# Second expert mixture in tiles of 256 slots, with weights stationary, tokens moving, and weights fetched per tile

**Trace summary.** The page is one execution under the profiler, slowest core; times in us unless marked ns, Lnnn a source line. Parts: engine busy times, 40 slices in busy tenths (PEclk is TensorE's granted clock), DMA queues, the critical chain, the costliest instruction groups (busy, mean ns, idle before and its releaser), DMA issues.

```text
span 1276.9 us, 26197 instructions
## 1 busy us (share of the span) xinstructions
PE 1078.3 (84%) x6722; PEld 757.6 (59%) x6748; DVE 706.6 (55%) x1607; ACT 786.4 (62%) x1838; POOL 493.4 (39%) x915
## 2 busy tenths in 40 slices
PE   3658799999999999999988999999356737999990
PEld 3524455555555555555535888888334536888880
DVE  7766566776666676677644444434488911111114
ACT  3426677877888787787764555555465504656553
POOL 4048773333333323333241333333314772333333
PEclk9879999999999999999989999999767977999995
DMA  9921100000000000000033111111530112211116
GB/s 201 171 47 43 34 32 1 2 0 0 0 0 0 0 0 0 0 0 0 2 132 86 46 45 43 45 44 36 171 115 27 49 51 60 54 49 45 52 33 197
DMA packets 70862, 61.04 MB, mean 48 GB/s; under 512 B 7980, under 2 KB 61264, under 8 KB 70803
## 3 DMA queue, kind: packets, MB, share of 16 engines
q1 hardware_dynamic: 61494, 43.06, 14.6%
q0 software_dynamic: 8640, 16.93, 4.1%
q10 hardware_dynamic: 672, 0.36, 0.1%
HBM read 31.83 MB, written 29.41 MB: 48 GB/s over the span
## 4 chain that ended last, share of the span: by engine, by line
PE 67%; POOL 10%; issue 6%; ACT 5%; SPq 4%; DVE 4%; DMA 3%; ACTq 0%; POOLq 0%
PE psum L1341 11%; PE psum L1225 10%; PE psum L1322 10%; PE psum L1282 10%; POOL sorted_rows L1464 8%; PE psum L1211 5%; PE psum L1133 5%; PE psum L1135 4%; PE psum L1134 4%; PE psum L1305 3%; ACT pT L1040 2%; ACT kz L1008 2%; SPq L434 2%; PE psum L1285 2%; SPq L427 2%
## 5 line engine op out<-in xcount | busy, mean ns | idle before, releaser
L729 DVE TENSOR_REDUCE mpart<-psum 128x4 f32<-128x512 f32 x576 | 364.1, 686 | 176.4 <-PE psum L1285 98.3
L1040 ACT ACTIVATE pT<-psum 128x512 f32<-128x512 f32 (+3 forms) x768 | 338.6, 499 | 130.0 <-PE psum L1341 123.0
L1341 PE MATMUL psum<-qm,kz 128*128 128x512 f32 (+2 forms) x768 | 289.4, 406 | 9.7 <-ACT pT L1040 8.6
L1541 POOL TENSOR_SCALAR_AFFINE_SELECT pT<-pT 128x128 f32<-128x128 f32 x512 | 150.3, 304 | 336.3 <-ACT pT L1040 330.8
L1282 PE MATMUL psum<-kz,qs 128*128 128x512 f32 x576 | 236.2, 426 | 15.0 <-ACT qs L1011 11.8
L1488 POOL DMA_INDIRECT expert_rows<-yo,destf x142 | 137.8, 970 | 281.8 <-ACT yo L939 171.3
L1341 PEld LDWEIGHTS psum<-qm,kz 128*128 128x128 f32 x768 | 140.4, 191 | 75.9 <-ACT pT L1040 58.1
L1322 PE MATMUL psum<-pT,Vs 128*32 128x512 f32 (+3 forms) x1536 | 164.4, 500 | 14.6 <-POOL pT L1541 14.5
L1282 PEld LDWEIGHTS psum<-kz,qs 128*128 128x128 f32 x576 | 107.9, 190 | 111.2 <-DVE mpart L729 79.6
L634 DVE TENSOR_TENSOR gl<-psum,gh 128x128 fp32r<-128x128 f32 x142 | 41.4, 292 | 229.0 <-ACT gh L914 229.0
L1464 POOL DMA_INDIRECT sorted_rows<-rows,slot_i x128 | 129.6, 1012 | 74.9 <-issue 36.2
(11 more groups left out here) (213 smaller groups left out, 1653.6 us busy)
## 6 DMA issues: line engine op xcount, KB each, us to landing
sorted_rows<-pad_rows SPq DMA_DIRECT2D x2, 4615.0 KB, 42.2
xg<-sorted_rows SPq DMA_DIRECT2D x142, 65.0 KB, 1.8
yback<-expert_rows SPq DMA_DIRECT2D x16, 512.0 KB, 7.4
wst<-in_W SPq DMA_DIRECT2D x4, 1024.0 KB, 6.3
expert_rows<-yo,destf POOLq DMA_INDIRECT x142, 2.2
xres<-in_x SPq DMA_DIRECT2D x4, 512.0 KB, 8.7
sorted_rows<-rows,slot_i POOLq DMA_INDIRECT x128, 2.3
vraw<-in_w SPq DMA_DIRECT2D x1, 2048.0 KB, 11.7
```

Source lines behind the costliest of these rows:

```text
L729: nc.vector.reduce_max(mpart[:, :, i, jt], psum[:, bank, :].rearrange("p (j k) -> p j k", j=HPG), AX).then_inc(sem("ring_vec"), 1)
L1040: nc.scalar.activation(pT[:, (g % 4) * HPG + j, 0:width], psum[:, bank, skip:skip + width], ACT.Exp, scale=HD ** -0.5).then_inc(sem("exp_d ...
L1341: nc.tensor.matmul(psum[:, 4 + (NB * n + u) % SCORES, 0:width + skip], kz[n % 2][:, j, jt * P:(jt + 1) * P], qm[n % 2][:, q0 - skip:q0 + w ...
L1541: nc.gpsimd.affine_select(out=blk, in_=blk, compare_op=ALU.is_ge, fill=0.0, base=0, pattern=[[1, P]], channel_multiplier=-1).then_inc(sem( ...
```

**Old kernel.**

- time, median of 3: 1279.91 us (1278.62 to 1280.37)
- span of the profiled execution: 1276.9 us
- TensorE busy: 1078.3 us (84%)
- ScalarE busy: 786.4 us (62%)
- VectorE busy: 706.6 us (55%)
- GpSimd busy: 493.4 us (39%)
- chain that ended last, by engine: PE 67%, POOL 10%, issue 6%, ACT 5%

**Computes.**

```python
logits = flat @ gate_w + gate_b
probs = jax.nn.softmax(logits, axis=-1)
top_p, top_i = jax.lax.top_k(probs, TOP_K)          # TOP_K = 2
...
for e in range(E):                                   # E = 8, D = 128, F = 512
    h = jax.nn.gelu(flat @ w1[e] + b1[e], approximate=False)
    y = h @ w2[e] + b2[e]
    out = out + comb[:, e:e + 1] * y
```

**Modification.** In the second mixture a tile has 256 slots (39 tiles, 78 half tiles). For each tile SyncE fetches its expert's w1 by DMA, three tiles ahead, and ScalarE and VectorE split it beside the rows. The weights are now the stationary operand and 256 tokens move, so h comes out transposed, with its bias b1 given per partition to the GELU. The activation's transposes and their copy, the bias product for b1, and the split of all first weights ahead of the stage are gone. VectorE instead of ScalarE copies y out. The first mixture's work is as it was.

```diff
+PAIR = 2 * P
+PAIR_TILES = TOPK * TOKENS // PAIR + EXPERTS - 1
+SUB_TILES = 2 * PAIR_TILES
...
+        def pair_loads(sp):
...
+                if s >= 3:
+                    sp.wait_ge(sem("pwl_ready"), s - 2)
+                sp.dma_start(praw[s % 3][:], w1[bass.ds(held[s % 8], 1), :, :].rearrange(
+                    "o d f -> d (o f)")).then_inc(sem(f"row_in_{4 + s % 3}"), 16)
...
+                sp.dma_start(px[:, s % 4], xs[1][s * PAIR:(s + 1) * PAIR, :].rearrange(
+                    "(a p) r -> p a r", p=P)).then_inc(sem(f"row_in_{s % 4}"), 16)
...
+        def pair_vector(v):
+            for s in range(PAIR_TILES + 2):
+                if s < PAIR_TILES:
...
+                    nc.vector.tensor_tensor(pgl[:, s % 2, :], psum[:, 7 * (s % 2), 0:PAIR],
+                                            pgh[:, s % 2, :].bitcast(F32), ALU.subtract).then_inc(
+                                                sem("pgl_ready"), 1)
+                    v.wait_ge(sem("pwh_ready"), s + 1)
+                    nc.vector.tensor_tensor(pwl[:, s % 2, :], praw[s % 3][:], pwh[:, s % 2, :].bitcast(F32),
+                                            ALU.subtract).then_inc(sem("pwl_ready"), 1)
...
+                    nc.vector.tensor_copy(pyo[:, o:o + 2, :],
+                                          psum[:, 5 + t % 2, 0:2 * D].rearrange("p (a d) -> p a d", a=2)).then_inc(
+                                              sem("pyo_ready"), 1)
...
-            v.wait_ge(sem("v_hi"), 1)
-            nc.vector.tensor_tensor(V1l[:], vraw[:], V1h[:].bitcast(F32), ALU.subtract).then_inc(sem("v_split"), 1)
...
+        def pair_scalar(a):
...
+                    nc.scalar.copy(pgh[:, s % 2, :], psum[:, 7 * (s % 2), 0:PAIR]).then_inc(sem("pgh_ready"), 1)
+                    a.wait_ge(sem(f"row_in_{4 + s % 3}"), 16 * (s // 3 + 1) + rows_in(4 + s % 3))
+                    nc.scalar.copy(pwh[:, s % 2, :], praw[s % 3][:]).then_inc(sem("pwh_ready"), 1)
...
+                    for k in range(FC):
+                        if k % 2 == 0:
+                            a.wait_ge(sem("ph_ready"), FC * t + k + 2)
+                        nc.scalar.activation(pact[:, t % 2, k, :],
+                                             psum[:, 1 + 2 * (t % 2) + k // 2, (k % 2) * PAIR:(k % 2 + 1) * PAIR],
+                                             ACT.Gelu, bias=b1t[:, bass.ds(held[t % 8] * FC + k, 1)]).then_inc(
+                                                 sem("pact_ready"), 1)
...
-            a.wait_ge(sem("v_in"), 16)
-            nc.scalar.copy(V1h[:], vraw[:]).then_inc(sem("v_hi"), 1)
...
+        def pair_tensor(pe):
...
+                    for k in range(2):
+                        last = nc.tensor.transpose(psum[:, 7 * (s % 2), k * P:(k + 1) * P], px[:, s % 4, k, 0:D], ident)
...
+                    for k in range(FC):
...
+                        nc.tensor.matmul(dst, pwh[:, t % 2, f], gh, start=True, stop=False)
+                        nc.tensor.matmul(dst, pwl[:, t % 2, f], gh, start=False, stop=False)
+                        nc.tensor.matmul(dst, pwh[:, t % 2, f], gl, start=False, stop=True).then_inc(
+                            sem("ph_ready"), 1)
...
+                    for k in range(2):
+                        dst = psum[:, 5 + t % 2, k * D:(k + 1) * D]
+                        nc.tensor.matmul(dst, ones_b[:], bz[:, bass.ds(e * D, D)], start=True, stop=False)
+                        for j in range(FC):
+                            last = nc.tensor.matmul(dst, pact[:, t % 2, j, k * P:(k + 1) * P],
+                                                    V2s[:, bass.ds(e * (FC * D) + j * D, D)],
+                                                    start=False, stop=(j == FC - 1))
+                    last.then_inc(sem("py_ready"), 1)
...
+        def pair_gpsimd(g):
+
+            for u in range(SUB_TILES):
+                g.wait_ge(sem("pyo_ready"), u // 2 + 1)
+                g.wait_ge(sem("dest_ready1"), u + 1)
+                g.indirect_dma_start(yc[1], bass.IndirectOffsetOnAxis(ap=destf[:, u % OUTS:u % OUTS + 1], axis=0),
+                                     pyo[:, u % OUTS, :], None, bounds_check=TOPK * TOKENS - 1,
+                                     oob_is_err=False).then_inc(sem(f"row_out_{u % OUTS}"), 16)
```

More of the change, by code:

```diff
@@ L64 @@
 C_PART = C_TOK2 + TT
-C_END = C_PART + SLOT_TILES
+C_END = C_PART + SUB_TILES
 def constants():
@@ L85, in program @@
             gate_w, gate_b, w1, b1, w2, b2, out):
-    xs = [nc.dram_tensor(f"sorted_rows_{l}", (SLOT_TILES * P, ROW), F32).ap() for l in range(2)]
-    bias_rows = nc.dram_tensor("bias_rows", (3, EXPERTS * (FF + D)), BF16).ap()
+    slots = (SLOT_TILES, SUB_TILES)
+    xs = [nc.dram_tensor(f"sorted_rows_{l}", (slots[l] * P, ROW), F32).ap() for l in range(2)]
+    bias_rows = nc.dram_tensor("bias_rows", (3, EXPERTS * D), BF16).ap()
     yc = [nc.dram_tensor(f"expert_rows_{l}", (TOPK * TOKENS, D), F32).ap() for l in range(2)]
@@ L219, in program @@
         lgT = at("lgT", Z + 72704, [4, CHUNK])
[L220 to L228, removed]
+        V2s = at("V2s", Z + 125952, [EXPERTS * FC * D])
+        b1t = at("b1t", Z + 109632, [EXPERTS * FC])
+        px = at("px", Z + 93184, [4, 2, ROW])
+        pact = at("pact", Z + 97344, [2, FC, PAIR])
+        pyo = at("pyo", Z + 105536, [OUTS, D])
+        praw = [at(f"praw{i}", Z + 142336 + 2048 * i, [FF]) for i in range(3)]
+        pwh = at("pwh", Z + 148480, [2, FF], F32R)
+        pwl = at("pwl", Z + 152576, [2, FF], F32R)
+        pgh = at("pgh", Z + 156672, [2, PAIR], F32R)
+        pgl = at("pgl", Z + 158720, [2, PAIR], F32R)
+        bz = at("bz", total - 2 * EXPERTS * D, [EXPERTS * D], BF16)
         S0 = Z + 122880
-        bias_c = at("bias_c", S0, [NB1])
-        bias_r = at("bias_r", S0 + 4 * NB1, [2, NB1])
-        bias_p = at("bias_p", S0 + 12 * NB1, [3, NB1], BF16)
+        bias_c = at("bias_c", S0, [D])
+        bias_r = at("bias_r", S0 + 4 * D, [2, D])
+        bias_p = at("bias_p", S0 + 12 * D, [3, D], BF16)
         psum = ctx.enter_context(nc.psum_tensor("psum", [P, 8, 512], F32))
@@ L382, in slot_uses, with mixture_loads @@
         def slot_uses(l, c):
[L384 to L390, removed]
+            return 16 * sum(len(range(c, slots[k], OUTS)) for k in range(l))
+        def mixture_loads(sp):
+            sp.wait_ge(sem("rows_sorted0"), 16 * TOPK * TT)
             for s in range(8):
-                sp.dma_start(tb[l].xg[:, s, :], xs[l][s * P:(s + 1) * P, :]).then_inc(sem(f"row_in_{s}"), 16)
+                sp.dma_start(tb.xg[:, s, :], xs[0][s * P:(s + 1) * P, :]).then_inc(sem(f"row_in_{s}"), 16)
             steady = (SLOT_TILES - 8) // 8 * 8
@@ L402, in mixture_loads, with experts_of @@
-                sp.dma_start(tb[l].xg[:, s % 8, :], xs[l][s * P:(s + 1) * P, :]).then_inc(
+                sp.wait_ge(sem("dest_ready0"), s - 7)
+                sp.dma_start(tb.xg[:, s % 8, :], xs[0][s * P:(s + 1) * P, :]).then_inc(
                     sem(f"row_in_{s % 8}"), 16)
+        def experts_of(engine, first):
+            end = min(first + 8, PAIR_TILES)
+            _, values = nc.values_load_multi_w_load_instructions(
+                tile_expert[0:1, first:end], engines=[engine], min_val=0, max_val=EXPERTS - 1,
+                skip_runtime_bounds_check_because="tile_expert is clamped to the experts on the chip")
+            return values
@@ new lines, in rows_in, with weights, rows @@
+        def rows_in(c):
+            return 16 * len(range(c, SLOT_TILES, 8))
+        def pair_loads(sp):
+            def weights(s):
+                if s % 8 == 0:
+                    held[:] = experts_of(mybir.EngineType.SP, s)
+                if s >= 3:
+                    sp.wait_ge(sem("pwl_ready"), s - 2)
+                sp.dma_start(praw[s % 3][:], w1[bass.ds(held[s % 8], 1), :, :].rearrange(
+                    "o d f -> d (o f)")).then_inc(sem(f"row_in_{4 + s % 3}"), 16)
+            def rows(s):
+                if s >= 4:
+                    sp.wait_ge(sem("dest_ready1"), 2 * (s - 3))
+                sp.dma_start(px[:, s % 4], xs[1][s * PAIR:(s + 1) * PAIR, :].rearrange(
+                    "(a p) r -> p a r", p=P)).then_inc(sem(f"row_in_{s % 4}"), 16)
+            held = []
+            sp.wait_ge(sem("experts_ready"), 1)
+            for s in range(3):
+                weights(s)
+            sp.wait_ge(sem("rows_sorted1"), 16 * TOPK * TT)
+            for s in range(4):
+                rows(s)
+            for s in range(PAIR_TILES):
+                if s + 3 < PAIR_TILES:
+                    weights(s + 3)
+                if s + 4 < PAIR_TILES:
+                    rows(s + 4)
@@ L427, in _ @@
                 sp.dma_start(xs[l].rearrange("(s p) r -> p s r", p=P),
-                             pad_rows[:].unsqueeze(1).to_broadcast([P, SLOT_TILES, ROW])).then_inc(
+                             pad_rows[:].unsqueeze(1).to_broadcast([P, slots[l], ROW])).then_inc(
                                  sem("pads_in"), 16)
```

(137 more changed lines are left out.)

90 lines of the change are left out of this document (51 added, 39 removed).

**Predicted.** It took TensorE's work to set the last expert stage's time. Terms: -32 us for tiles, +2 for first split and last scatters, -3 ahead of the stage, +2 for register loads, -31 in all: 1249 us, range 1237 to 1272.

**Outcome.** Run time went down by 2.9%.

| | before | after |
|---|---|---|
| time, median | 1280.14 us (1278.62 to 1283.01) | 1244.88 us (1244.12 to 1246.18) |
| ratio to before | | 0.9713, 95% interval 0.9689 to 0.9736 |
| span of the profiled execution | 1276.9 us | 1242.7 us |

What follows compares the result with a forecast made beforehand.

Steps and rivals of the forecast that it cites:

- TensorE's work at 39 x 3.65 = 142 us after: Last expert stage: 39 tiles of 256 slots at 3.65 us each, 142 us, 32 us less than 71 x 2.45 = 174.
- its price of 0.12 us for a product of 256 columns with its own weight load: TensorE in the last expert stage: each of twelve products a tile takes 0.12 us, 1.44 us together.
- ScalarE (2.5 us a tile) and GpSimd (about 2.5 us) stay under TensorE: Last expert stage: ScalarE's six instructions and GpSimd's two scatters a tile, each near 2.5 us, stay under TensorE's 3.65 us.
- 2 us for the first tile's split and the last tile's second scatter: Ends of the last expert stage: waiting for the first split and leaving as two scatters add about 2 us together.
- 3 us back ahead of the stage: Before the last expert stage: without VectorE's large weight split, a scatter no longer takes 4.06 us, so 3 us come back.
- I allow 2 us for register loads: Final term of the sum: 2 us added for register loads, turning -33 us into -31.
- the other 12 us are filling, draining and a slow start: Old last expert stage, 186.00 us: beyond 174 us of steady tiles, the remaining 12 us are filling, draining and slow start.
- the first part of the kernel at no change: Kernel's first part, until the second layer's slots are ready: the sum has no term for it.
- Its strongest way to lose: Last expert stage: fresh weight loads don't hide, products take 0.20 us, 37 us more, ending at 1286 us; slower given 0.09.

**Why the time fell, and where the prediction was right and wrong.**

The main cause is work taken off TensorE, which sets the stage's time. In the middle of the changed stage TensorE is busy 50.00 of 50 us, and 256 slots take 3.67 us where two tiles of 128 took 4.90. With weights stationary, h comes out already transposed, so the transposes of GELU's output fall away: putting the eight of a tile back made the changed kernel about 32 us slower (a tile 4.53 in place of 3.67 us). The bias b1 went into ScalarE's GELU: leaving its product out of the kernel before made that 12.2 us faster. Against this stand the seven extra half tiles that tiles of 256 slots pad to (78 in place of 71): 7 x 1.84 = 13 us. The products with the first weights themselves cost about the same in both forms, twelve at 0.12 us against six at 0.23 us for 256 slots.

A further part is the old stage's hardware loop, of eight tiles a turn: with the loop alone written out, the kernel before got 6.5 us faster and its stage 6.0 us shorter. The changed stage has no loop.

These parts add up to within some 2 us. The old 71 tiles spent 71 x 0.44 = 31 us in transposes of the activation, by the distance between starts. With 12 us for the b1 product (14 by the tile's time, of which 2 were lost again in longer turns of the loop) and 6 us for the loop that makes 49 us less, and 13 us more for padding leaves 36 us, where the stage from its first transpose to its last landed scatter fell by 36.5 us, from 188.9 to 152.4.

Point by point:

- The prediction put TensorE's work at 39 x 3.65 = 142 us after, 32 us under the 174 us before. Measured: a tile takes 3.67 us, 143 us in all. Right, and so is its price of 0.12 us for a product of 256 columns with its own weight load.
- It held that ScalarE (2.5 us a tile) and GpSimd (about 2.5 us) stay under TensorE. Right in kind. Its sum for ScalarE is off, as six instructions at its 0.38 us are 2.3 us; ScalarE is busy 32.85 of 50 us, or 2.4 us a tile. GpSimd's scatters came out dearer, 1.19 us on average in place of 0.97, as the first of each pair takes about 1.5 us while VectorE splits the weights; this stays hidden under TensorE.
- It charged 2 us for the first tile's split and the last tile's second scatter. Measured: from the first transpose to the first product it is 2.5 us in place of 2.1, and from the last product's end to the last landing 5.2 us in place of 3.2, together about 2.4 us more. Right.
- It counted 3 us back ahead of the stage, where the VectorE split of all first weights, under which a scatter took 4.06 us, is gone. The way from ready slots to the last scatter fell from 86.4 to 82.9 us, and with a subtraction of the same size put back it was 86.4 again. Right. The Trainium skill's page SBUF — State Buffer, section Who interferes with whom, says that a VectorE instruction with two SBUF inputs contends with a GpSimd instruction that reads SBUF; the trace agrees, a scatter taking 4.28 us instead of 0.96.
- The step that failed is its last term, "I allow 2 us for register loads", together with its reading that "the other 12 us are filling, draining and a slow start". Six of those 12 us were the turns of the hardware loop in the old stage, and in the changed stage the tiles start 3.67 to 3.68 us apart from the third on, with no gap where the register loads stand. The term should have been about -6 us and not +2, and the stage fell by 36.5 us where the prediction's terms for it make 28.
- It put the first part of the kernel at no change. There the slots of the second layer were ready 4.7 us later. The padding fill of the second sorted buffer grows from 71 to 78 blocks, and the small bias load which attention waits for stands behind the fills. The larger fill alone cost the kernel before 2.8 us (interval 0.4 to 5.2) and let attention start 2.6 us later; in the changed kernel a shorter bias load (1.43 in place of 2.46 us) stands against it. The later start, 3.0 us in the profiled kernel after, was 1.2 and 1.8 us in two kernels that hold this part of the change, beside one that does not on the same chip. So only a part of the 4.7 us is explained.
- That 1249 us came out near 1244.88 is in part luck: some 8 us that the loop term missed to one side and the 4.7 us lost ahead of the stage to the other partly cancel.
- Its strongest way to lose, products at 0.20 us because weight loads don't hide, did not occur: starts are 0.12 us apart though each load shows 0.19 us.

Of the 4.7 us, 1.7 arise behind attention's start. At its end one group of GpSimd's selects takes 7.12 us after and 5.08 us before. It took 7.13 us also in kernels with all of attention as before, so it isn't put down to the change; what decides it was not tried.

**What to carry to other kernels.**

Where a product's result must be transposed for the next product, ask first whether swapping the stationary and the moving operand gives it transposed already; the bias per column then becomes one per partition, and an activation that follows anyway can take it as its bias operand. With fresh 128x128 weights for each product, give it many moving columns (here 256 cost 0.12 us, where 128 cost 0.11). When tiles are made larger, follow every size that grows with them back to the first microsecond, and look for loop turns in the row of tile starts before calling the rest of a stage filling and draining.

**What the runs showed of the hardware.**

- A product of the split float32r operands with its own weight load takes 0.11 us at 128 columns, 0.12 us at 256 and 0.23 us at 512, at a granted clock of 1.00 (2.4 GHz). Half of the columns save 0.01 us of 0.12, so the columns do not set the 0.11 us. It is no floor for every type: the bfloat16 output bias with 128 columns, in the same stream, takes 0.07 us to the next start (1102.62 to 1102.69). That the weight load sets it is likely but not shown apart from other costs of a product. The Trainium skill's page TensorE: Matmul & The Clock Gate, section LDWEIGHTS (loading the stationary operand), gives the load's time as its columns divided by 1.2, in ns; for 128 columns that is 107 ns, an estimate from that page. The 0.11 us agree with it, while the load's shown duration is 0.19 us.
- A turn of the hardware loop, with its register loads, cost TensorE 0.8 to 1.1 us in the old stage, where it was the limit, and 1.1 to 1.5 us with b1's product left out, where a tile takes 2.25 us.
- One VectorE subtraction of two 128x4096 operands in SBUF holds up a scatter on GpSimd for about 3.3 us; a subtraction of 0.69 us stretches one by 0.5 us.
